# Four buffers of gathered rows, two of them in the accumulator, and fewer weight splits on GpSimd, in a Flamingo block with a mixture of experts

**Profiler page.** The page is one execution under the profiler, slowest core; times in us unless marked ns, Lnnn a source line. Parts: engine busy times, 40 slices in busy tenths (PEclk is TensorE's granted clock), DMA queues, the critical chain, the costliest instruction groups (busy, mean ns, idle before and its releaser), DMA issues.

```text
span 2113.1 us, 29496 instructions
## 1 busy us (share of the span) xinstructions
PE 2042.2 (97%) x10502; PEld 1717.9 (81%) x10502; DVE 1484.5 (70%) x2202; ACT 1097.6 (52%) x1975; POOL 810.1 (38%) x560
## 2 busy tenths in 40 slices
PE   7999999999999999999999999999999999859998
PEld 6888888888888888888888888888888888747776
DVE  5777667777777778776777787776677686683332
ACT  4555555565555555555655554655555545553333
POOL 1333333363333333443333333443333333344544
PEclk9999999999999999999999999999999999969999
DMA  4656544545666544547555445545454544644554
GB/s 135 150 128 146 130 120 103 127 107 151 147 149 146 135 110 103 127 115 183 118 144 143 121 109 132 124 108 147 109 129 118 135 101 102 184 173 81 101 95 73
DMA packets 247855, 267.25 MB, mean 126 GB/s; under 512 B 101080, under 2 KB 183000, under 8 KB 247712
## 3 DMA queue, kind: packets, MB, share of 16 engines
q1 hardware_dynamic: 236816, 241.35, 46.3%
q0 software_dynamic: 9552, 21.93, 5.3%
q10 hardware_dynamic: 1344, 2.10, 0.3%
HBM read 113.16 MB, written 21.82 MB: 64 GB/s over the span
## 4 chain that ended last, share of the span: by engine, by line
PE 85%; DVE 6%; DMA 4%; issue 2%; ACT 1%; SPq 1%; POOL 0%; POOLq 0%; DVEq 0%; ACTq 0%
PE ps_proj L22 14%; PE ps_proj L24 13%; PE ps_proj L23 13%; PE ps_scores L22 6%; PE ps_scores L23 6%; PE ps_scores L24 6%; PE ps_oT L22 5%; PE ps_oT L23 5%; PE ps_oT L24 5%; PE ps_out L22 3%; PE ps_out L24 2%; PE ps_out L23 2%; DMA tile_rows<-h_rows,tile_rows 1%; DVE pT_lo L922 1%; DMA out_dram<-e_y,tile_rows 1%
## 5 line engine op out<-in xcount | busy, mean ns | idle before, releaser
L711 POOL TENSOR_TENSOR pT_lo<-moved,pT_hi 128x512 fp32r<-128x512 f32 x252 | 326.6, 1307 | 666.1 <-ACT pT_hi L766 628.8
L816 ACT ACTIVATE probs<-ps_scores,neg_max 128x1024 f32<-128x1024 f32 x252 | 281.4, 1117 | 130.9 <-DVE neg_max L1089 111.1
L1089 DVE TENSOR_REDUCE neg_max<-ps_scores 128x1 f32<-128x1024 f32 x256 | 313.4, 1224 | 35.1 <-PE ps_scores L24 23.5
L1096 DVE STREAM_TRANSPOSE blocks<-probs 128x1024 f32<-128x1024 f32 x252 | 311.2, 1235 | 0.0
L766 ACT ACTIVATE pT_hi<-moved 128x512 fp32r<-128x512 f32 x504 | 277.6, 625 | 42.7 <-DMA moved<-blocks 34.4
L22 PE MATMUL ps_proj<-wvp_hi,ctxT_hi 128*128 128x256 f32 x1024 | 291.2, 284 | 7.5 <-DVE kT_second_lo L922 5.5
L24 PE MATMUL ps_proj<-wvp_hi,ctxT_lo 128*128 128x256 f32 x1024 | 290.2, 283 | 0.0
L23 PE MATMUL ps_proj<-wvp_lo,ctxT_hi 128*128 128x256 f32 x1024 | 290.0, 283 | 0.0
L922 DVE TENSOR_TENSOR v_lo<-ps_proj,v_hi 128x256 fp32r<-128x256 f32 x256 | 106.1, 414 | 160.2 <-ACT v_hi L766 159.3
L22 PEld LDWEIGHTS ps_proj<-wvp_hi,ctxT_hi 128*128 128x128 f32 x1024 | 195.9, 191 | 17.7 <-DVE kT_second_lo L922 5.4
L22 PE MATMUL ps_oT<-pT_hi,v_hi 128*128 128x512 f32 x512 | 204.3, 399 | 4.0 <-DVE pT_lo L922 3.9
(11 more groups left out here) (277 smaller groups left out, 4369.7 us busy)
## 6 DMA issues: line engine op xcount, KB each, us to landing
moved<-blocks SPq DMA_DIRECT2D x1008, 128.0 KB, 2.4
wqk_raw<-in_L_xattn_Wk_dram SPq DMA_DIRECT2D x64, 256.0 KB, 3.4
wqk_raw<-in_L_xattn_Wq_dram SPq DMA_DIRECT2D x64, 256.0 KB, 3.2
wv_raw<-in_L_xattn_Wv_dram SPq DMA_DIRECT2D x32, 512.0 KB, 4.9
wo_raw<-in_L_xattn_Wo_dram SPq DMA_DIRECT2D x64, 256.0 KB, 2.6
w_raw<-_ffn_expert_gate_up_dram SPq DMA_DIRECT2D x16, 512.0 KB, 6.5
stage<-in_ctx_dram SPq DMA_DIRECT2D x96, 64.0 KB, 2.4
stage<-in_x_dram SPq DMA_DIRECT2D x4, 1024.0 KB, 5.8
```

Of the source, the lines that this page charges most:

```text
L711: nc.gpsimd.tensor_tensor(out, whole, high.bitcast(F32), ALU.subtract).then_inc(ready, 1)
L816: nc.scalar.activation(probs[:, i % 2] if n < N - 1 else last_probs[:, i], ps_scores[i % 2][:], ACT.Exp, bias=neg_max[:, ring, i:i + 1], a ...
L1089: nc.vector.tensor_reduce(neg_max[:, ring, i:i + 1], ps_scores[i % 2][:], AX_X, ALU.max, negate=True).then_inc(max_ready, 1)
L1096: nc.vector.transpose(blocks[:, :, i].rearrange("p c k j -> p k c j"), probs[:, i % 2].rearrange("p (k c j) -> p k c j", c=NB, j=BLK)).the ...
```

**Timings so far.**

| | before |
| --- | --- |
| median of 3 runs | 2113.67 us (2110.73 to 2113.93) |
| the profiled execution | 2115.07 us, span 2113.1 us |
| TensorE busy over the span | 2042.2 us (97%) |
| VectorE busy | 1484.5 us (70%) |
| GpSimd busy | 810.1 us (38%) |
| TensorE busy, 1820 to 1860 us | 32.70 of 40 us, granted clock 0.96 |
| TensorE busy, 1860 to 1880 us | 9.89 of 20 us, granted clock 0.63 |
| TensorE busy, 1880 to 1900 us | 7.19 of 20 us, granted clock 0.50 |
| TensorE busy, 1940 to 1980 us | 40.00 of 40 us, granted clock 1.00 |
| TensorE busy, 2060 to 2113 us | 44.45 of 53 us, granted clock 0.98 |

**Computes.**

```python
def attention(inputs_q, inputs_kv, Wq, Wk, Wv, Wo):
    q = (inputs_q @ Wq).reshape(b, sq, H, HD) * (1.0 / np.sqrt(HD))
    k = (inputs_kv @ Wk).reshape(b, skv, H, HD)
    v = (inputs_kv @ Wv).reshape(b, skv, H, HD)
    attn = jax.nn.softmax(jnp.einsum('bqhd,bkhd->bhqk', q, k), axis=-1)
    return jnp.einsum('bhqk,bkhd->bqhd', attn, v).reshape(b, sq, H * HD) @ Wo

x = x + jnp.tanh(g_xattn[0]) * attention(_layernorm(x), ctx, Wq, Wk, Wv, Wo)

hs = _layernorm(x).reshape(-1, 512)              # 2048 tokens
probs = softmax(hs @ router_gate.T)              # 8 experts
topk_scores, topk_idx = top_k(probs, 2)          # scores then divided by their sum
# every token goes through its two experts:
#   inter = token @ expert_gate_up[e]; h = inter[1::2] * silu(inter[0::2])
#   row   = (h @ expert_down[e]) * score, added to the token's row
x = x + jnp.tanh(g_ffn[0]) * rows_summed_by_token
```

**Change tried.** The gathered rows get four buffers in place of two; the third and the fourth lie in the attention's accumulator `acc`, which the last routing step also uses for its temporaries. GpSimd issues the gather of tile j ahead of the scatter of tile j - 4 (before: of tile j - 3). The tanh of the gate is multiplied into the head's output `oT` when it is copied and split, and the product `row_gate` goes away. GpSimd splits 8 units of expert weights in place of 11; VectorE splits the other 16, three of them in tiles 1, 2 and 3, and TensorE waits in tiles 0 to 4 for its own expert only, where it waited for all of them in tile 1.

```diff
-    UNITS_OF_POOL = 11
+    UNITS_OF_POOL = 8
...
-        h = tile_rows[:, 0:2 * (D + E)].rearrange("p (f d) -> p f d", f=2)
+        h = [rows[:, f * (D + E):(f + 1) * (D + E)] for rows in (tile_rows, acc_flat) for f in range(2)]
...
-                        high(oT[0][:], ps_oT[:], oT_high)
+                        nc.scalar.activation(oT[0][:], ps_oT[:], ACT.Copy, scale=tanh_gate).then_inc(oT_high, 1)
...
-                        low(oT[1][:], ps_oT[:], oT[0][:], oT_low)
+                        nc.vector.scalar_tensor_tensor(out=oT[1][:], in0=ps_oT[:], scalar=tanh_gate, in1=oT[0][:].bitcast(F32),
+                                                       op0=ALU.mult, op1=ALU.subtract).then_inc(oT_low, 1)
...
                         nc.vector.reciprocal(row_inv[:], row_sum[:, (ring + 2) % GROUP]).then_inc(row_steps, 1)
-                        dve.wait_ge(row_steps, 2 * (n - 2) + 1)
-                        nc.vector.tensor_scalar(row_gate[:], row_inv[:], tanh_gate[:], None,
-                                                ALU.mult).then_inc(row_steps, 1)
...
-                                                       scalar=row_gate[:, i:i + 1], in1=acc[:, i],
+                                                       scalar=row_inv[:, i:i + 1], in1=acc[:, i],
...
-            def split_rest():
-                for u in range(first + 2, WEIGHT_UNITS):
+            def split_rest(j):
+                rest = {0: range(first + 2, WEIGHT_UNITS - 3), 1: [WEIGHT_UNITS - 3], 2: [WEIGHT_UNITS - 2], 3: [WEIGHT_UNITS - 1]}
+                for u in rest.get(j, ()):
                     w_low(u)
...
-            if j >= 2:
-                pool.wait_ge(hT_done, j - 1)
-                pool.wait_ge(gain_ready, j - 1)
-            nc.gpsimd.indirect_dma_start(h[:, parity], None, h_rows,
+            if j >= 4:
+                pool.wait_ge(hT_done, j - 3)
+                pool.wait_ge(gain_ready, j - 3)
+            nc.gpsimd.indirect_dma_start(h[j % 4], None, h_rows,
...
         for j in range(TILES):
-            gather(j, j % 2)
             if j == 2:
                 pool.wait_ge(experts_listed, 2)
-            if j >= 3:
-                add(j - 3, (j - 3) % 2)
-        for j in range(TILES - 3, TILES):
+            gather(j, j % 2)
+            if j >= 4:
+                add(j - 4, (j - 4) % 2)
+        for j in range(TILES - 4, TILES):
             add(j, j % 2)
...
             if inside(j, 0, TILES - 1):
                 hT_of(j + 1, 1 - parity)
+            if j:
+                split_rest(j)
...
-            if j == 0:
+            if j < 5:
                 pe.wait_ge(experts_ready, e + 1)
-            elif j == 1:
+            elif j == 5:
                 pe.wait_ge(experts_ready, experts)
```

More of the change, by code:

```diff
@@ L1120, in slot @@
                         if i == 0:
-                            dve.wait_ge(row_steps, 2 * (n - 1))
+                            dve.wait_ge(row_steps, n - 1)
                             dve.wait_ge(acc_moved, 16 * (2 * ((n - LOOKBACK) // H) + 1))
                         nc.vector.scalar_tensor_tensor(out=acc[:, i], in0=out_bank(QT * (n - 2) + i)[:],
-                                                       scalar=row_gate[:, i:i + 1], in1=acc[:, i],
+                                                       scalar=row_inv[:, i:i + 1], in1=acc[:, i],
                                                        op0=ALU.mult, op1=ALU.add).then_inc(out_bank_free, 1)
@@ L1447, in expert_programs @@
     assert TILES % 2 == 1 and TILES >= 5
-    gathered = [sem(f"e_gathered{i}") for i in range(2)]
+    gathered = [sem(f"e_gathered{i}") for i in range(4)]
     hT_done = sem("e_hT_done")
@@ L1475, in gather @@
         def gather(j, parity):
-            if j >= 2:
-                pool.wait_ge(hT_done, j - 1)
-                pool.wait_ge(gain_ready, j - 1)
-            nc.gpsimd.indirect_dma_start(h[:, parity], None, h_rows,
+            if j >= 4:
+                pool.wait_ge(hT_done, j - 3)
+                pool.wait_ge(gain_ready, j - 3)
+            nc.gpsimd.indirect_dma_start(h[j % 4], None, h_rows,
                                          bass.IndirectOffsetOnAxis(ap=slot_token[:, j:j + 1], axis=0)
-                                         ).then_inc(gathered[parity], 16)
+                                         ).then_inc(gathered[j % 4], 16)
         def add(j, parity):
@@ L1549, in hT_of @@
             e = dve.value_load(tile_expert[0:1, j:j + 1], min_val=0, max_val=E - 1)
-            dve.wait_ge(gathered[parity], 16 * (j // 2 + 1))
+            dve.wait_ge(gathered[j % 4], 16 * (j // 4 + 1))
             if j >= 2:
                 dve.wait_ge(act_ready, j - 1)
-            nc.vector.tensor_copy(gain[:, parity:parity + 1], h[:, parity, bass.ds(D + e, 1)]).then_inc(gain_ready, 1)
+            nc.vector.tensor_copy(gain[:, parity:parity + 1], h[j % 4][:, bass.ds(D + e, 1)]).then_inc(gain_ready, 1)
         def actT_of(j, parity):
@@ L1562, in step @@
                 hT_of(0, 0)
-                split_rest()
+                split_rest(0)
             if inside(j, 1, TILES):
@@ L1577, in hT_of @@
         def hT_of(j, parity):
-            pe.wait_ge(gathered[parity], 16 * (j // 2 + 1))
+            pe.wait_ge(gathered[j % 4], 16 * (j // 4 + 1))
             if inside(j, 2, TILES):
@@ L1582, in hT_of @@
             for k in range(KT):
-                ins = pe.transpose(ps_hT[parity][:, k * P:(k + 1) * P], h[:, parity, k * P:(k + 1) * P], ident[:])
+                ins = pe.transpose(ps_hT[parity][:, k * P:(k + 1) * P], h[j % 4][:, k * P:(k + 1) * P], ident[:])
             ins.then_inc(hT_done, 1)
```

**Forecast.** TensorE was taken as busy nearly without a gap over the heads, VectorE's short steps as setting the pace from there to the slot list, and gather waits as the tiles' loss: 2113.7 - 6 - 4.8 = 2102.9, said 2103 us, range 2099 to 2108.

**Effect.** Faster: a run takes 0.56% less time than it did.

The changed kernel takes 2102.86 us (median of 6 runs, 2101.78 to 2106.36), the kernel before, run beside it, 2114.12 us (6 runs, 2110.73 to 2117.86): 11.3 us less. The ratio is 0.9944 with a 95% interval of 0.9931 to 0.9956, so the time fell by 0.4 to 0.7%.

What follows compares the result with a forecast made beforehand.

Steps and rivals of the forecast that it cites:

- 6 us before the first gather: From last head to slot list: VectorE's seven splits and TensorE's logits end near 1876 instead of 1882.0 us, 6 us gained.
- 4.8 us in the tiles: In the 39 tiles: TensorE's waits for gathers behind waiting scatters, 4.8 us beside the first, all covered by one more tile of lead.
- Four normalized rows in 2.1 us in place of 5.6 us: After the last head: with three GpSimd splits, done before normalization starts, four rows take about 2.1 us, 3.5 less.
- One microsecond off the cast: After the last head: VectorE's cast of 243 columns, 1.55 us beside GpSimd's splits, gets about 1 us shorter.
- 1.5 us from the gate's product: After the last head: the 2.4 us product leaves the path; about 1.5 gained, as the first output product ends near 1859.2.
- Three late splits on VectorE cost nothing: In tiles 1 to 3: VectorE's three late splits of about 1.2 us fall into its idle time and cost nothing.
- The rival, that a scatter's later place would hold up its result buffer: In 39 tiles: result-buffer copies wait 0.4 us each, costing 16 us against 11 gained, 2118 us; given little, slower 0.04.

**Why the prediction was right, and where its steps were off.**

It was forecast that the time falls by about 11 us, from 2113.7 to 2103 us; it fell by 11.3 us, to 2102.86 us. The forecast had two terms, 6 us before the first gather and 4.8 us in the tiles. The profiles give 4.9 us and 6.0 us, so one term was too large by 1.1 us, the other too small by 1.2 us. That the sum came so close is in part luck: the two errors cancel.

**The main causes of the outcome.** In the 39 tiles of token rows, the gathers that fetch a tile's rows came late because GpSimd's program had a scatter ahead of them that waited for the scatter before. With nothing changed but the four buffers and the scatters four tiles behind the gathers in place of three, the tiles took 191.7 us in place of 197.8 us and the kernel 7.0 us less (ratio 0.9965, 0.9953 to 0.9978). With the four buffers and the scatters still three tiles behind, in one run, the tiles took 199.2 us: the order is what counts. Whether it would do with two buffers wasn't tried. Before the tiles, VectorE's operations stretched beside GpSimd's splits of expert weights. With nothing changed but 8 units in place of 11 on GpSimd, and VectorE's last three splits spread over tiles 1 to 3, the way from the last head's output to the first gather fell from 40.1 to 35.9 us and the kernel took 3.0 us less by the ratio (0.9986, 0.9975 to 0.9998). Folding the gate alone changed nothing that can be told (ratio 1.0002, 0.9991 to 1.0012). By their ratios the separate edits give 7.4 and 3.0 us, the whole change 11.8 us; the rest lies within the intervals.

**Four normalized rows in 2.1 us in place of 5.6 us: right.** The forecast was that the last batch's rows shrink once GpSimd has only three splits to make beside that stage. They took 1.92 us in the changed kernel, and also in the kernel where GpSimd kept all its splits but made them only after the rows. The Trainium skill's page "SBUF — State Buffer", section "Who interferes with whom", says that VectorE and GpSimd share a pair of ports which one instruction holds to its end, that `tensor_scalar` and `cast` may take that pair, and that a VectorE instruction with at most one input in SBUF, outside the modes that use both of VectorE's port pairs, doesn't contend. This case's traces agree: the gate's product of 128x4 takes 2.38 us beside a split and 0.23 us alone, while the accumulation of 128x512 into `acc`, with one of its two tensors read from the matmul's bank and the other from SBUF, takes 0.73 to 0.75 us both beside the splits in the changed kernel and with no split beside it in the kernel whose GpSimd splits began only after the rows.

**But not all of the 3.5 us arrived.** The rows gave 3.7 us and the routing's first step came 3.1 us nearer to them (14.2 us from the start of the rows to it before, 11.1 us after). Behind the rows VectorE splits seven units in 8.04 us, and it now waits another 0.80 us (0.24 us before) for TensorE's logits. Their operands are copied by ScalarE, between its own copies of weights. The forecast had VectorE's seven splits and TensorE's logits both end 6 us earlier. Counted from the last copy of a head's output, the splits end 5.5 us earlier and the logits only 4.9 us.

**One microsecond off the cast: half of it.** The forecast had a cast of VectorE, which stands ahead of the rows, shorten by about 1 us. From the start of the statistics' last step (`ln_mv`) to the reciprocal behind the cast it was 1.89 us and is 1.41 us. The cast itself fell from 1.55 to 0.62 us, but the square root on ScalarE stands behind seven copies of weights (6.72 us in a row), and VectorE waits 0.49 us for it.

**1.5 us from the gate's product: right at its place, wrong as a term of a sum.** The forecast took the product's removal as a gain of its own, on top of the others. From the split of the head's output to the first accumulation it was 3.28 us and is 1.82 us. Alone the fold brought 0.2 us to the first gather, because the rows then took 7.19 us: GpSimd's six splits set their end. On top of the fewer splits it brought 0.8 us. Most of the rest went to the wait for the square root, and about 0.1 us to the copy and the split of the head's output, which take 0.69 and 0.75 us with the gate in them and took 0.60 and 0.69 us without. So the fold and the fewer splits bring 0.2 and 4.2 us one by one and 4.9 us together: what one is worth hangs on the other, and the prediction added them as if it didn't.

**4.8 us in the tiles: the right cause, too small by 1.2 us.** The prediction took TensorE's idle time before its turning matmuls as the loss. A late gather costs more than that: in the kernel before, a turning with 0.26 us of idle time ahead of it came 5.46 us after the one before, where 4.96 us is usual. The weight load, which starts each matmul, sat idle 9.8 us over 14 such places after the first tile, against 4.8 us over 6 for the matmuls themselves (waits of the weight load in the kernel before, 1904 to 2105 us):

```profile
PEld ps_scores L1583 <- DMA tile_rows<-h_rows,tile_rows: 9.8, 14, 1.9
```

The loss lies between these two; the distance between turnings gives it. The same holds in the four other kernels with the old order: their tiles lose 4.8 to 9.2 us against 191.7 us, and the matmuls' idle time is 3.5 to 6.5 us, in each at least 1.3 us below the loss (in one of them a stretch at a lower clock adds to the loss).

**Three late splits on VectorE cost nothing: right.** With three units fewer on GpSimd VectorE splits three more, the last three in tiles 1, 2 and 3. They take 1.22 us each, as elsewhere, and the tiles with them take 191.8 us, without them 191.7 us.

**The rival, that a scatter's later place would hold up its result buffer (16 us): it didn't occur.** TensorE is busy in all of a stretch of 160 us of the tiles, in which it sat idle for 4.2 us in the kernel before.

**Left open.** Whether the heads themselves got faster or slower by the fold isn't settled: their ends scatter by over 3 us between profiles, more than any effect of it. Neither are the 0.7 us at the very end explained. TensorE's looser wait for the experts' weights in tiles 0 to 4 wasn't separated from the splits spread over tiles 1 to 3; both together left the tiles as they were (198.2 us against 197.8 us).

**What to carry to other kernels.**

When a small operation takes ten times its usual time, look at which other engine has an instruction open over the same microseconds, and move or drop that one's work; and before moving it, ask what it will stand beside next, since a group that shows no stretch may simply never have overlapped. More buffers help only if the engine that issues the loads comes to them in time: count in its program how many tiles lie between a load's issue and its use, and which waits stand ahead of it. Terms that relieve the same wait don't add up, and a stage's loss is better read from the distance of its periods than from the idle time in front of one instruction.

**What the runs showed of the hardware.**

Two fp32 subtractions with both inputs in SBUF, one on VectorE (1.21 us alone) and one on GpSimd (2.37 us alone), each took 3.3 to 3.4 us when both engines had such work in a row, and VectorE's followed each other every 3.24 to 3.30 us: 0.3 us less than the two times added. In that kernel, whose six GpSimd splits began only after the rows, VectorE's seven splits took 18.74 us in place of 8.04 us, and the kernel was slower than before by 0.28%. The Trainium skill's page "SBUF — State Buffer", section "Who interferes with whom", says that a VectorE instruction with two inputs in SBUF contends with a GpSimd instruction that reads SBUF; by that rule the second one waits for the first to finish, and the trace agrees nearly in full, to those 0.3 us.

In the one run with four buffers and the old order of gathers and scatters, TensorE waited 2.01 us in the middle of busy tiles. The granted clock over the 20 us around and behind that wait was 0.91, so a part of it ran at the lower of the two levels, and the next tile took 1.4 us longer than usual. In the kernel with GpSimd's splits behind the rows TensorE also waited 2.0 us once, and its clock stayed at 1.00. What decides between the two wasn't tried.
